# Small inputs as two single rows, and another order of PE's work behind the last output chunk

**Trace summary.** One profiled execution on the slowest core, in us unless ns is written; L12 is line 12 of the kernel. 1 busy time (PEld: TensorE's weight loads), 2 busy tenths in 40 slices (PEclk: granted clock), 3 DMA queues, 4 the chain that ended last, 5 costly groups with the idle time before them and its releaser, 6 DMA issues.

```text
span 132.2 us, 2290 instructions; the slowest of 8 cores (129.9 to 132.2 us)
## 1 busy us (share of the span) xinstructions
PE 101.3 (77%) x954; PEld 59.9 (45%) x954; DVE 41.6 (31%) x118; ACT 27.5 (21%) x67; POOL 13.8 (10%) x30
## 2 busy tenths in 40 slices
PE   0699999999404796778798989784579459976990
PEld 0334543443204514364648747281419029544590
DVE  0130425066940102726242534224032220501152
ACT  0230101052460001123132331223011301420310
POOL 3030000006686000000000000000000000000060
PEclk9999999999995559999999999999779986999599
DMA  3979999999999999999999999999999999996002
GB/s 100 277 223 316 354 312 329 366 332 350 322 369 340 325 335 347 337 350 322 335 317 307 350 340 337 340 347 298 355 337 352 342 327 347 257 301 214 0 0 79
DMA packets 7730, 39.28 MB, mean 297 GB/s; under 512 B 1346, under 2 KB 1730, under 8 KB 3748
## 3 DMA queue, kind: packets, MB, share of 16 engines
q1 hardware_dynamic: 7008, 38.87, 89.0%
q10 hardware_dynamic: 708, 0.22, 0.9%
HBM read 38.82 MB, written 0.26 MB: 296 GB/s over the span
## 4 chain that ended last, share of the span: by engine, by line
DMA 43%; PE 40%; issue 6%; DVE 5%; ACT 2%; SPq 1%; DVEq 0%
DMA weights<-chunk 40%; PE bank L584 12%; PE bank L724 6%; PE bank L688 4%; DMA w_sb<-w 3%; PE bank L577 3%; PE bank L614 3%; PE bank L603 3%; PE bank L609 3%; PE bank L740 2%; PE bank L785 2%; DVE g_rows L516 2%; ACT g_turned L388 1%; SPq L251 1%; PE bank L598 1%
## 5 line engine op out<-in xcount | busy, mean ns | idle before, releaser
L688 PE MATMUL bank<-weights,ctx_tail_sb 128*32 128x128 f32 x512 | 19.4, 301 | 9.5 <-issue 6.9
L688 PEld LDWEIGHTS bank<-weights,ctx_tail_sb 128*32 128x32 f32 x512 | 15.2, 120 | 13.9 <-issue 12.0
L584 PE MATMUL bank<-w_sb 128*128 128x512 f32 x32 | 16.4, 671 | 4.5 <-DMA w_sb<-w 4.5
L724 PE MATMUL bank<-weights,k_turned 128*32 128x512 f32 x64 | 11.2, 690 | 3.4 <-DMA weights<-chunk 3.4
L724 PE MATMUL bank<-weights,v_turned 128*32 128x512 f32 (+2 forms) x88 | 9.7, 527 | 3.6 <-DMA weights<-chunk 3.6
L584 PEld LDWEIGHTS bank<-w_sb 128*128 128x128 f32 x32 | 6.7, 217 | 12.6 <-issue 8.1
L740 PE MATMUL bank<-prob_turned,vo_rows 128*128 128x128 f32 x64 | 10.8, 313 | 0.1
L785 PE MATMUL bank<-g_turned,q_turned 128*128 128x128 f32 x64 | 9.0, 284 | 2.1 <-ACT g_turned L388 2.1
L329 POOL TENSOR_TENSOR x_lo<-x_turned,x_hi 128x256 fp32r<-128x256 f32 x2 | 1.5, 733 | 84.6 <-ACT x_hi L420 84.6
L740 PEld LDWEIGHTS bank<-prob_turned,vo_rows 128*128 128x128 f32 x64 | 9.3, 217 | 1.5 <-issue 0.7
L516 DVE COPY g_rows<-bank 128x512 f32<-128x512 f32 x8 | 5.5, 690 | 13.4 <-PE bank L724 13.4
(11 more groups left out here) (103 smaller groups left out, 105.1 us busy)
## 6 DMA issues: line engine op xcount, KB each, us to landing
weights<-chunk SPq DMA_DIRECT2D x30, 1024.0 KB, 24.5
w_sb<-w SPq DMA_DIRECT2D x4, 512.0 KB, 7.8
weights<-chunk SPq DMA_DIRECT2D x3, 512.0 KB, 33.0
sp_mask<-sparse_mask SPq DMA_DIRECT2D x1, 1024.0 KB, 13.0
ffn_w<-ffn_weight SPq DMA_DIRECT2D x1, 1024.0 KB, 15.2
bias_tail_sb<-bias_tail SPq DMA_DIRECT2D x1, 512.0 KB, 17.5
weights<-chunk SPq DMA_DIRECT2D x2, 256.0 KB, 25.2
x_rows<-x SPq DMA_DIRECT2D x1, 256.0 KB, 5.9
```

The costliest lines, as they stand in the source:

```text
L584: mm = pe.matmul(mix_ps[c][:], w12_sb[:, d, 0, cols(c)], w12_sb[:, d, 1, :], start=d == 0, stop=d == DC - 1)
L688: mm = pe.matmul(dst[group_rows(j), 0:P], ctx_of[:, c, :], w[:, c, j, :], start=c == 0, stop=c == DC - 1)
L724: mm = pe.matmul(dst[group_rows(j), at], rows[:, group_rows(j)], w[:, j, of_axis, :], start=True, stop=True)
```

**Timings so far.**

- time, 3 runs: 134.06, 134.16, 135.97 us; median 134.16
- the profiled execution's own time: 133.97 us
- its span on the slowest core: 132.2 us
- spans of the 8 cores: 129.9 to 132.2 us
- mean granted TensorE clock of the cores: 0.906 to 0.933
- PE busy: 101.3 us, 77% of the span
- DVE, ACT, POOL busy: 41.6, 27.5, 13.8 us
- DMA: 39.28 MB, mean 297 GB/s
- chain that ended last: DMA 43%, PE 40%, issue 6%, DVE 5%, ACT 2%

**Computes.**

```python
# x, ctx: (8, 128, 512), mask: (8, 128, 128) keep mask; D = 512, 32 heads of 128
attn = einsum('ds,td->st', w1, w2) * sparse_mask
x = x + gelu(einsum('bds,st->bdt', layernorm(x), attn) + b2)          # exact gelu

h = rmsnorm(layernorm(x)) * ln_weight
score = (h @ w_q.T) by heads . (ctx @ w_k.T) by heads + position_bias
score = where(mask, softmax(where(mask, score, -inf)), 0)
x = x + layernorm(x) + (score . (ctx @ w_v.T) by heads) @ w_out.T

# feed forward with a LoRA adapter that is chosen by the batch element's number
n = layernorm(x)
seg = searchsorted(lora_start_indices, arange(8), side='right') - 1
adapter = clip(seg - 1, 0, 2)
x = x + n @ weight.T + bias + where(seg > 0, (n @ A[adapter].T) @ B[adapter].T, 0)
```

**Change tried.** The batch number and the LoRA start indices become one row, and b2, ffn_bias and ln_weight become another, which lies in the space that g_rows, g_turned and vo_rows use later. PE turns the ln row into columns with four products by a one-element operand, and spreads the count of started segments to all partitions with a fifth; DVE copies the columns out and applies the LoRA switch behind the sparse mask's work. In the last unit PE does its three output products first, then its four sums, and then x's turns back and the feed-forward products, of which the first high-by-high pair no longer stands between the third and the fourth sum.

```diff
--- before.py
+++ after.py
...
@@ -82,7 +82,8 @@
         k_rows, v_rows = sb("k_rows", [P, D]), sb("v_rows", [P, D])
         k_turned = sb("k_turned", [P, 2, full.per_chunk, P])
         v_turned = sb("v_turned", [P, 2, full.per_chunk, P])
-        g_rows, g_turned, vo_rows = sb("g_rows", [P, D]), sb("g_turned", [P, D]), sb("vo_rows", [P, D])
+        late = sb("late", [P, 3 * D])
+        g_rows, g_turned, vo_rows = (late[:, i * D:(i + 1) * D] for i in range(3))
 
         bias_of = {fast: sb("bias_tail_sb", [P, HEADS * TAIL])[:], full: w12_sb[:].rearrange("p c m t -> p (c m t)")}
         score = sb("score", [P, P])
@@ -103,15 +104,15 @@
         ident = sb("ident", [P, P])
         mean_of = sb("mean_of", [P, P])
         ones_row = sb("ones_row", [1, P])
-        b2_row = sb("b2_row", [1, D])
-        ffn_bias_row = sb("ffn_bias_row", [1, D])
+        small_row = late[0:1, :]
+        b2_row, ffn_bias_row, ln_row = (small_row[:, i * D:(i + 1) * D] for i in range(3))
         lora_a_sb = sb("lora_a_sb", [P // 2, D])
         lora_b_sb = sb("lora_b_sb", [P // 2, D])
         keep_u8 = sb("keep_u8", [P, P], U8)
         neg_mask = sb("neg_mask", [P, P])
         ln_cols = sb("ln_cols", [P, DC])
         ints = sb("ints", [P, N_STARTS + 3], I32)
-        starts_i, batch_i = ints[:, 0:N_STARTS], ints[:, N_STARTS:N_STARTS + 1]
+        starts_i, batch_i = ints[0:1, 0:N_STARTS], ints[0:1, N_STARTS:N_STARTS + 1]
         rank_i, flag_i = ints[:, N_STARTS + 1:N_STARTS + 2], ints[:, N_STARTS + 2:N_STARTS + 3]
 
         numbers = sb("numbers", [P, 96])
@@ -126,14 +127,14 @@
         var_x, var_x1, var_x2, neg_mean, neg_mean_1, minus_half = (few() for _ in range(6))
         rstd_x, shift_x, rstd, shift, rstd_1, mean_sq, rms, q_scale, q_shift, rstd_2 = (few() for _ in range(10))
         any_keep, early_keep = few(), few()
-        starts_f, started, batch_f = few(N_STARTS), few(N_STARTS), few()
-        rank_f, second, third, wanted, n_started, lora_on = (few() for _ in range(6))
+        starts_f, started, batch_f, n_started = few(N_STARTS)[0:1, :], few(N_STARTS)[0:1, :], few()[0:1, :], few()[0:1, :]
+        rank_f, second, third, wanted, lora_on = (few() for _ in range(5))
         top, row_scale = few(fast.heads), few(fast.heads)
 
 
         bank = [ctx.enter_context(nc.psum_tensor(f"bank{i}", [P, D], F32)) for i in range(8)]
         mix_ps, turn_ps, y_ps, spread_ps = bank[1:5], bank[5], bank[6], bank[7]
-        lora_ps, center_ps = bank[1:5], bank[7]
+        lora_ps, center_ps, columns_ps = bank[1:5], bank[7], bank[0]
 
         x2_turn_ps = bank[0:2]
         g_ps, vo_ps, g_turn_ps, s_ps, k_ps, v_ps = bank[2:8]
...
@@ -336,11 +339,8 @@
         @block.scalar
         def _(act):
             act.dma_start(keep_u8[:], keep_mask).then_inc(keep_in, 16)
-            act.dma_start(b2_row[:], b2.unsqueeze(0)).then_inc(small_in, 16)
-            act.dma_start(ffn_bias_row[:], ffn_bias.unsqueeze(0)).then_inc(small_in, 16)
-            act.dma_start(ln_cols[:], ln_weight).then_inc(small_in, 16)
-            act.dma_start(starts_i, lora_starts.partition_broadcast(P)).then_inc(lora_in, 16)
-            act.dma_start(batch_i, batch_index.partition_broadcast(P)).then_inc(lora_in, 16)
+            act.dma_start(small_row, small_rows).then_inc(small_in, 16)
+            act.dma_start(ints[0:1, 0:N_STARTS + 1], lora_numbers).then_inc(numbers_in, 16)
             act.dma_start(lora_a_sb[0:RANKS, :], lora_a).then_inc(lora_in, 16)
             act.dma_start(lora_b_sb[0:RANKS, :], lora_b).then_inc(lora_in, 16)
             act.preload_act_table(ACT.Gelu)
@@ -357,7 +357,7 @@
             act.wait_ge(rstd_done, 3)
             act.wait_ge(x1_done, 1)
             act.activation(q_rows[:], acc[:], ACT.Identity, bias=q_shift, scale=q_scale).then_inc(q_normed, 1)
-            act.wait_ge(small_in, 48)
+            act.wait_ge(ln_copied, 1)
             act.wait_ge(q_turn_done, 1)
             for c in range(DC):
                 act.activation(q_turned[:, c, :], turn_ps[:, cols(c)], ACT.Copy,
@@ -449,24 +449,28 @@
             dve.tensor_scalar(flag_i, spread_ps[:, 0:1], 0.0, None, ALU.is_gt).then_inc(flag_done, 1)
 
             dve.wait_ge(iota_done, 1)
-            dve.wait_ge(lora_in, 64)
+            dve.wait_ge(numbers_in, 16)
             dve.tensor_copy(starts_f, starts_i)
             dve.tensor_copy(batch_f, batch_i)
             step(dve.tensor_copy(rank_f, rank_i))
-            dve.tensor_scalar(started, starts_f, batch_f, None, ALU.is_le)
             dve.tensor_scalar(second, rank_f, float(lora_rank), 2.0, ALU.is_ge, ALU.add)
-            step(dve.tensor_scalar(third, rank_f, float(2 * lora_rank), None, ALU.is_ge))
-            dve.tensor_reduce(n_started, started, AXIS_X, ALU.add)
-            step(dve.tensor_tensor(wanted, second, third, ALU.add))
-            step(dve.tensor_tensor(lora_on, n_started, wanted, ALU.is_equal))
-            dve.tensor_scalar(lora_a_sb[0:RANKS, :], lora_a_sb[0:RANKS, :], lora_on[0:RANKS, :], None,
-                              ALU.mult).then_inc(lora_masked, 1)
+            dve.tensor_scalar(third, rank_f, float(2 * lora_rank), None, ALU.is_ge)
+            step(dve.tensor_scalar(started, starts_f, batch_f, None, ALU.is_le))
+            dve.tensor_tensor(wanted, second, third, ALU.add)
+            dve.tensor_reduce(n_started, started, AXIS_X, ALU.add).then_inc(n_started_done, 1)
 
 
             dve.wait_ge(sp_in, 16)
             for c in range(DC):
                 dve.wait_ge(mix_done, c + 1)
                 dve.tensor_tensor(mix[:, c, :], mix_ps[c][:], sp_mask[:, c, :], ALU.mult).then_inc(mix_masked, 1)
+
+            dve.wait_ge(columns_done, 1)
+            dve.tensor_copy(ln_cols[:], columns_ps[:, 0:DC]).then_inc(ln_copied, 1)
+            step(dve.tensor_scalar(lora_on, columns_ps[:, DC:DC + 1], wanted, None, ALU.is_equal))
+            dve.wait_ge(lora_in, 32)
+            dve.tensor_scalar(lora_a_sb[0:RANKS, :], lora_a_sb[0:RANKS, :], lora_on[0:RANKS, :], None,
+                              ALU.mult).then_inc(lora_masked, 1)
 
 
             dve.wait_ge(gelu_done, 1)
@@ -593,7 +597,11 @@
                     turn(turn_ps, norm_rows, DC).then_inc(x_turn_done, 1)
 
             pe.wait_ge(ones_done, 2)
-            pe.wait_ge(small_in, 48)
+            pe.wait_ge(small_in, 16)
+            for c in range(DC):
+                pe.matmul(columns_ps[:, c:c + 1], ln_row[0:1, cols(c)], ones_row[0:1, 0:1], start=True, stop=True)
+            pe.wait_ge(n_started_done, 1)
+            pe.matmul(columns_ps[:, DC:DC + 1], ones_row[0:1, :], n_started, start=True, stop=True).then_inc(columns_done, 1)
             pe.wait_ge(flag_done, 1)
             pe.matmul(spread_ps[:], ones_row[0:1, :], ffn_bias_row[0:1, :], start=True, stop=True).then_inc(spread_done, 1)
             pe.matmul(y_ps[:], ones_row[0:1, :], b2_row[0:1, :], start=True, stop=False)
@@ -823,16 +831,11 @@
                     add_last(0, c)
                 if m is not None:
                     pe.wait_ge(v_turn_copied, m + 1)
-                last_by_weights(1, 0)
-                last_by_weights(1, 1)
+                for i in range(3):
+                    last_by_weights(1, i)
                 add_last(1, 0)
                 add_last(1, 1).then_inc(x2_turn_done, 1)
-                last_by_weights(1, 2)
                 add_last(1, 2)
-
-                pe.wait_ge(ffn_w_lo_done, DC)
-                rows_of_x2(0)
-                forward(0, 0, (hi_hi,))
                 add_last(1, 3).then_inc(x2_turn_done, 1)
 
             general = branch(pe)
@@ -841,9 +844,13 @@
             with pe.Else():
                 attention(fast)
 
-            forward(1, 0, (hi_hi, hi_lo))
-            forward(0, 0, (hi_lo,))
+            rows_of_x2(0)
+            pe.wait_ge(ffn_w_lo_done, DC)
+            for i in range(2):
+                forward(i, 0, (hi_hi,))
             rows_of_x2(1)
+            for i in range(2):
+                forward(i, 0, (hi_lo,))
             for i in range(2):
                 forward(i, 0, (lo_hi,))
             forward(0, 1, (hi_hi, hi_lo))
...
```

More of the change, by code:

```diff
@@ L47, in stream_order, with build @@
     return order
-def build(nc, x, keep_mask, w12, sparse_mask, b2, chunks, ctx_tail, ctx_all, bias_tail, bias_all, ln_weight,
-          ffn_weight, ffn_bias, lora_a, lora_b, lora_starts, batch_index, out, lora_rank):
+def build(nc, x, keep_mask, w12, sparse_mask, small_rows, lora_numbers, chunks, ctx_tail, ctx_all, bias_tail,
+          bias_all, ffn_weight, lora_a, lora_b, out, lora_rank):
     S, D = x.shape
@@ L57, in build @@
     RANKS = lora_a.shape[0]
-    N_STARTS = lora_starts.shape[0]
+    N_STARTS = lora_numbers.shape[1] - 1
     ORDER = stream_order(CHUNKS)
@@ L142, in build @@
         last_vo_ps, x2_ps, f_ps = (vo_ps, g_turn_ps, g_ps, s_ps, g_turn_ps), (vo_ps, g_ps), (k_ps, v_ps)
+        numbers_in = sem("numbers_in")
         w12_in = [sem(f"w12_in{c}") for c in range(DC)]
@@ L163, in build @@
```

(11 more changed lines are left out.)

**After the run.** The edit saved 0.63% of the run time.

| | before | after |
|---|---|---|
| median of 33 runs | 134.56 us | 133.82 us |
| lowest and highest | 133.47, 136.22 us | 132.55, 136.99 us |
| ratio, 95% interval | | 0.9937, 0.9917 to 0.9957 |
| span of the profiled execution, by core | 129.9 to 132.2 us | 130.0 to 132.3 us |
| packets of ACT's queue | 708 | 276 |

The kernel became 0.85 us faster (134.56 us times 0.0063), and 133.6 us had been predicted. Ratios, and means over several runs, are taken from the undisturbed runs alone, without those in which the cores of one die were granted a lower clock and the time was some per cent longer. The two profiled executions are no guide to the gain: they took 133.97 and 134.07 us, with slowest cores of 132.2 and 132.3 us, and on both of these cores the granted clock falls in the tail, the stretch of work behind PE's last waits for weights. So what follows reads all eight cores.

A forecast was written before the change was run, and what follows sets the result against it. The prediction took weight transfers to bound the kernel almost to its end, followed by a tail of nearly all PE work. From 134.2 us, minus 0.6 for the stream, plus 0.0 for the tail, it gave 133.6 us, range 132.5 to 134.6.

The forecast's parts named there:

- its two terms: The forecast's changes to the end: 0.6 us saved in the weights' stream, and 0.0 us in the tail.
- The sum: The forecast's arithmetic: 134.2 - 0.6 + 0.0 = 133.6 us.
- The weights' stream bounds the kernel: Weight transfers bound the kernel almost to its end; about 9 us, nearly all PE's, follow PE's last wait for one.
- The small rows cost the stream 0.6 us: Replacing ACT's rows of a few bytes saves at least 0.27 us, at most 1.7 us; 0.6 us taken.
- the whole dip of 1.7 us: Stream between 5 and 10 us: 219 GB/s against 329 in the next 5 us, 0.55 MB or 1.7 us missing.
- The dip between 5 and 10 us is in part the large transfers' own: Reason for taking 0.6 us of the 1.7 us dip: large transfers start there too.
- The new products and copies early on: Early in the kernel they delay PE by under 1 us, and it waits for the stream later anyhow.
- The tail stays as it is: Behind PE's last weight wait: same PE work, no gap to lose, last forward product does not move; 0.0 us.
- The strongest way to slower: Stream keeps its end and the order opens 0.5 us tail waits: 134.7 us; slower by over 2% got 0.03.

**Why the predicted time was right, though one of its two terms was not.**

The median came out at 133.82 us, where 133.6 us was predicted, and the ratio of 0.9937 (interval 0.9917 to 0.9957) makes the kernel 0.85 us faster than before. The main cause is the removal of the 384 rows of 4 to 16 bytes from ACT's queue: they had taken stream time from the weights, about 0.6 us. The new order of PE's last work adds 0.24 us.

The hit is partly luck, in two ways. The sum started at 134.2 us, the median of three runs, and 33 runs gave 134.56 us; this start, 0.4 us low, more than made up for the 0.24 us of gain that the sum left out. And 0.6 us for the stream was a choice inside bounds of 0.27 and 1.7 us, not worked out from a row.

**The weights' stream bounds the kernel, so that time saved in it reaches the end.** Right. With only the inputs changed, PE began its tail at 121.83 us on the mean core, against 122.46 us on the same chip with the old inputs and the new order. Over the runs on that chip the mean core's span was 0.56 us shorter than before with the inputs changed alone (133.19 and 133.75 us), and 0.19 us shorter with the order changed alone.

**The small rows cost the stream 0.6 us, somewhere between their own engine time of 0.27 us and the whole dip of 1.7 us.** Right, and the cause is shown and not only argued. The changed kernel with twelve loads of 128 small rows added (1,536 rows, four times what the change removed) took 1.0355 of the kernel before; with twelve loads of one row each at the same place it took 0.9921. In the first the mean core moved 284.0 GB/s between 2 and 40 us, in the second 315.4. Those 31.4 GB/s over 38 us are 1.19 MB, 3.6 us of a stream of 335 GB/s, or 0.9 us for 384 rows. The mean core's span, averaged over the runs, differed by 3.1 us (135.17 and 132.05 us), 0.8 us for 384. The same number of rows issued some 7 us later took 2.4 us of stream, 0.6 us for 384. These shares take the price as proportional to the number of rows, which no run tests. All of them are at least twice the engine time in which the profile shows the rows busy, so the lower bound of the prediction was no estimate of the price: with the twelve loads, small packets were busy for 2.2% of the engines' time on the slowest core between 15 and 40 us, while a fifth of it was idle.

The Trainium skill, page "DMA: Bandwidth & Descriptors", section "Specifications", says that transfers below 512 B don't reach line rate. The trace agrees for the small packets themselves: in that stretch 1,044 of them moved 0.01 MB in 2.2% of the engines' time, the large ones 5.69 MB in 77.7%. The larger part of the price is the idle time beside both: with one-row loads the large transfers filled 99.1%.

**The dip between 5 and 10 us is in part the large transfers' own.** Right. On the mean core it went from 245 to 270 GB/s and did not close; between 2 and 20 us that core moved 287.2 GB/s before and 296.1 after, still below the 342.6 of 20 to 40 us.

**The new products and copies early on delay PE by under 1 us, and it waits for the stream later anyhow.** The size was wrong, the rest right. ACT's gelu, which follows PE's early products, started 1.9 us later on the mean core (29.68 us in place of 27.76), and as late with the inputs changed alone. 1.2 us of it lie ahead of the products with the sparse mask. On three cores the mean granted clock was 0.50 to 0.73 between 24 and 30 us, behind the new small products; before it was 1.00 on all eight. PE still waited for weights at the tail's start, and a chunk of weights still landed 20 to 24 us after its issue, so nothing shows that this cost time at the end.

**The tail stays as it is, since PE had no gap in it and the last result waits for PE's last forward product.** This step failed. That PE had no gap was read from one core, and that core's clock had fallen to 0.50 just there. At full clock PE waited 0.27 us for ACT's copy of the first output product ahead of the first sum, on seven of the eight cores. The third product now stands in that gap, so x2's first half, said to come 0.5 us later, is copied 3.71 us behind the tail's start as before, and PE ends its forward products 0.15 us sooner (the last pair started 7.57 us behind the tail's start and now 7.42 us). Nor did the last result wait for PE, not even on the core that was read: there DVE's residual ended at 128.82 us and the last results began at 128.92 us. They followed the residual, at the end of a chain from the second statistics, and started 0.15 us behind the start of PE's last pair. That chain now begins 0.63 us sooner (6.10 us behind the tail's start, then 5.47), where up to 0.46 us was said, so that PE decides, and the results start 0.06 us behind the start of its last pair. The 0.15 us that PE is sooner and these 0.09 us make the tail 7.48 us in place of 7.72 us. With the order alone changed it took 7.47 to 7.48 us, with the inputs alone 7.72 us. The term was 0.0 us and measured -0.24 us.

**The strongest way to slower, new waits of 0.5 us in the tail.** It did not come. PE's weight load now waits 0.20 us for ACT's copy before x's first turn back, and DVE waits 0.48 us for PE at the end, but that wait replaces work of its own chain.

The sum: 0.6 us from the stream and 0.24 us from the tail are 0.84 us, and 0.85 us was measured. So close a match is partly chance, for the stream's part came out between 0.45 us (PE's start of the tail in the two executions before and after) and 0.63 us. The parts alone gave ratios of 0.9969 and 0.9966, whose product is 0.9935. Each of these two intervals reaches to 1.0008, so the split rests on the traces and the cores' spans and not on the two times.

What stays open is why the small packets make the engines idle. The runs show the idle time, that it goes with the rows and not with the loads, and that the two queues' packets alternate one for one while both have work, but not what the engines waited for between them. Nor do they part the number of rows from their spread over 128 partitions, as each one-row load went to one partition.

**What to carry to other kernels.**

Where one stream of large transfers bounds the kernel, count the packets of the other queues and not their bytes: bring small vectors as one row and let PE spread or turn them, even if the loads are off every critical path, for here 384 rows of under 5 KB in all cost 0.6 us and 1,536 cost 4%. That pays where PE waits for the stream later: here the turning and spreading, with the slower clock behind it, held PE up by 1.9 us early on, which PE's later waits for weights took in. Read a tail on several cores and not only on the slowest, because the slowest may be the one whose clock fell, and the gaps and waits that decide on the others are hidden there. And put nothing on the critical path behind a load of many small rows that shares the engines with a deep stream.

**What the runs showed of the hardware.**

- **Small packets cost the cores unequally.** With the twelve loads of 128 rows one core moved 239 GB/s between 2 and 40 us and four others 311 to 315; on average over the runs the slowest core's span was 8.2 us longer than the fastest's, against 2.5 us with twelve one-row loads. As the slowest core is what counts, 3.1 us on the mean core became 5.8 us on the slowest (139.17 and 133.36 us).
- **They land late, as each waits its turn.** The last of the twelve loads, 128 rows of 4 bytes, was issued at 10.3 us and landed by 49.9 us, while the large transfers went on. With nothing on PE's path waiting for these loads, the slowest core moved 162 large and 162 small packets between 20 and 25 us, then 172 and 172, then 184 and 184 in the next two stretches of 5 us. The Trainium skill, page "DMA: Bandwidth & Descriptors", section "Queues, rings and completion order", says that an engine takes turns between its queues packet by packet. The trace agrees, with these equal counts.
- **Tiny products can be followed by a slower clock.** Behind PE's five new products of one column (1.3 us of PE) three of eight cores went at 0.50 (1.2 GHz) for some or all of 24 to 30 us, and the products with the sparse mask took 5.4 to 6.2 us on them in place of 3.7. With the inputs changed alone two cores did the same. None of the eight did there before, and none with the order changed alone. No run shows which trait of these products matters.
- **A fall of TensorE's granted clock in the tail costs more than this whole change.** Before, one core went at 0.50 (1.2 GHz) from about 122 to 125 us and took 8.94 us for a tail that took 7.72 us elsewhere; after, three cores took 8.77 to 8.88 us in place of 7.48. All four had waited between 1.5 and 2.0 us for weights just before or at the tail's start, but cores that had waited 1.46 and 1.97 us there kept 2.4 GHz, so the wait alone does not tell which core it will be.
